# Own products by GpSimd in pairs of steps, rings of six, five states by diagonals, and banks of sums opened by u times D

### What does this kernel compute?

```python
x_dbl = einsum('bld,ed->ble', layernorm(x), W_xproj)        # u = layernorm(x)
delta = softplus(einsum('blr,dr->bld', x_dbl[..., :64], W_dt) + b_dt)
Bm, Cm = x_dbl[..., 64:80], x_dbl[..., 80:96]
h = exp(delta * A) * h + delta * Bm * u                     # for each step l, state n, channel d
y = einsum('bdn,bn->bd', h, Cm)
x = x + y + u * D_param                                     # then x + ffn(layernorm(x))
```

### What does the change do?

GpSimd makes nearly all products of the own half, two runs in one instruction (128x1024, or 128x2x256 in the split part); VectorE keeps three half products at the ends of the split halves. The rings of `hh` and `pp` hold six runs, the gather goes six runs behind the fill. Five states instead of four go by diagonals; each has a place of its own and all are made before the first product. The skip products open the banks of `y` (`start` for a = 0), eight of the sixteen at run 3, the others one by one from run 12 on. Some buffers move into memory that the lead leaves free. Transposes that keep TensorE busy are added in the wait for the lead's second and fourth `du`.

```diff
     PART_OF = [0, 0, 1, 2]
-    WARM_UP, WARM_DELTA, WARM_FFN = 24, 28, 26
+    WARM_UP, WARM_FFN = 24, 26
     WARM_TILES = [0, 8, 4]
...
         made[pool_turn] += 1
-    OWN_DIAG = [3, 6, 9, 12]
+    OWN_DIAG = [2, 5, 8, 10, 13]
     OWN_SCALED = [n for n in range(NS) if n not in OWN_DIAG]
     SECOND = STEPS
-    PROD_BY_DVE = list(range(6, STEPS - SPLIT, 8)) + [SECOND - 3, SECOND - 1, RUNS - 1]
+    units = [(r, 2, 'pool') for r in range(0, STEPS - SPLIT, 2)]
+    for j, count, engine in [(0, 2, 'pool'), (2, 2, 'pool'), (4, 2, 'pool'), (6, 1, 'pool'), (7, 1, 'dve'),
+                             (8, 2, 'pool'), (10, 2, 'pool'), (12, 2, 'pool'), (14, 2, 'dve')]:
+        units.append((STEPS - SPLIT + j, count, engine))
     EARLY, LOW = 3, 2
...
     LEAD_FILLS = 3
-    BEHIND = 3
+    BEHIND = 6
+    RING = 6
+    GATHERED_BY = {SECOND: SECOND - 4, SECOND + 1: SECOND - 2, SECOND + 2: SECOND, SECOND + 3: SECOND, SECOND + 4: SECOND,
+                   SECOND + 5: SECOND + 2, SECOND + 6: SECOND + 2, SECOND + 7: SECOND + 4}
     ABS_BY_DVE = (0,)
...
     AT = dict(
+        warm_delta=28, warm_dut1=10, warm_dut2=0, warm_dut3=10,
         pe_ut0=3, pe_ut1=5, pe_ut2=6, pe_ut3=9, pe_dc0=7, pe_dc1=9, pe_dc2=13, pe_dc3=13, pe_bt=17, pe_z0=19, pe_z1=20,
...
     b_dram = nc.dram_tensor("b_dram", (N_DIRECT, CH), F32).ap()
-    SKIP_FROM = 12
+    SKIP_FROM, SKIP_FIRST = 12, 2
     DIAG_AT = [None, None, 1, 1, 2, 14, 15, 36, 37, 41, 46, 56]
...
         bt = sb("bt", [P, 2, NT, NS])
-        dg = sb("dg", [P, 2, NT, P])
+        dg_more = sb("dg_more", [P, 2, NT, P])
+        dg = [delta[:, LEAD, j].rearrange("p (t q) -> p t q", t=NT) for j in range(ND)] + [dg_more[:, 0], dg_more[:, 1]]
         hh = sb("hh", [P, 4, CH])
...
         hst = sb("hst", [P, STEPS])
+        more = ut[:, LEAD]
+        hh_pairs = [hh[:, 0:2], hh[:, 2:4], more[:, 0:2]]
+        pp_pairs = [pp[:, 0:2], pp[:, 2:4], more[:, 2:4]]
         st6 = sb("st6", [P, 2, NT, 6])
...
                        for k in range(WP)]
-        PROD_BY_POOL = [r for r in range(RUNS) if r not in PROD_BY_DVE]
-        prod_of = [(prod_dve, PROD_BY_DVE.index(r) + 1) if r in PROD_BY_DVE else (prod_pool, PROD_BY_POOL.index(r) + 1)
-                   for r in range(RUNS)]
+        prod_of = []
+        for first, count, engine in units:
+            before = sum(1 for u in units if u[0] < first and u[2] == engine)
+            prod_of += [(prod_dve if engine == 'dve' else prod_pool, before + 1)] * count
+        def hh_of(r):
+            return hh_pairs[r % RING // 2][:, r % 2]
+        def pp_of(r):
+            return pp_pairs[r % RING // 2][:, r % 2]
+        def product_operands(first, count):
+            s, lo, hi = runs[first]
+            n = s // ND
+            per = NS // CG
+            at, wide = first % RING // 2, slice(first % 2, first % 2 + count)
+            rows = cb[:, n // per, n % per * CH + lo:n % per * CH + hi].unsqueeze(1).to_broadcast([P, count, hi - lo])
+            return pp_pairs[at][:, wide, lo:hi], hh_pairs[at][:, wide, lo:hi], rows
         def span(c, g):
...
                 def diagonal(c, j, n):
                     pool.wait_ge(bt_ready, c + 1)
-                    if c == OWN and j >= 2:
-                        pool.wait_ge(fill_done, last_fill_of_diag[j - 2] + 1)
-                    nc.gpsimd.tensor_tensor(lead_dg[:, j] if c == LEAD else dg[:, j % 2], ident[:, :].unsqueeze(1).to_broadcast([P, NT, P]),
+                    if c == OWN:
+                        pool.wait_ge(dsum_ready, ND)
+                    nc.gpsimd.tensor_tensor(lead_dg[:, j] if c == LEAD else dg[j], ident[:, :].unsqueeze(1).to_broadcast([P, NT, P]),
                                             bt[:, c, :, n:n + 1].to_broadcast([P, NT, P]), ALU.mult).then_inc(dg_ready, 1)
                 def direct(k, n, a):
...
                         direct(k, n, a)
-                def product(r):
-                    s, lo, hi = runs[r]
-                    n = s // ND
-                    per = NS // CG
-                    if r == min(q for q in PROD_BY_POOL if runs[q][0] // (ND * per) == n // per):
-                        pool.wait_ge(cb_in[n // per], 16)
-                    pool.wait_ge(step_done, STEPS + r + 1)
-                    if r >= 4:
-                        pool.wait_ge(gather_done, r - 3)
-                    nc.gpsimd.tensor_tensor(pp[:, r % 4, lo:hi], hh[:, r % 4, lo:hi],
-                                            cb[:, n // per, n % per * CH + lo:n % per * CH + hi], ALU.mult).then_inc(prod_pool, 1)
-                for r in range(RUNS):
-                    for j, n in enumerate(OWN_DIAG):
-                        if r == n * ND - 10:
-                            diagonal(OWN, j, n)
-                    if r in PROD_BY_POOL:
-                        product(r)
+                for j, n in enumerate(OWN_DIAG):
+                    diagonal(OWN, j, n)
+                def product(first, count):
+                    last = first + count - 1
+                    pool.wait_ge(cb_in[runs[first][0] // ND // (NS // CG)], 16)
+                    pool.wait_ge(step_done, STEPS + last + 1)
+                    if last >= RING:
+                        pool.wait_ge(gather_done, last - RING + 1)
+                    out, state, rows = product_operands(first, count)
+                    nc.gpsimd.tensor_tensor(out, state, rows, ALU.mult).then_inc(prod_pool, 1)
+                for first, count, engine in units:
+                    if engine == 'pool':
+                        product(first, count)
                 count = [0]
...
                         act.wait_ge(abs_second, k - CG)
-                    nc.scalar.activation(ut[:, LEAD].rearrange("p a t -> p (a t)"), raw[k], ACT.Abs,
+                    nc.scalar.activation(dut[:, LEAD].rearrange("p t d -> p (t d)"), raw[k], ACT.Abs,
                                          accum_out=wsum[:, k + 1:k + 2]).then_inc(abs_second, 1)
...
                     s = runs[r][0]
-                    nc.scalar.activation(hst[:, s:s + 1], hh[:, r % 4, HALF_CH - 1:HALF_CH], ACT.Copy).then_inc(carried, 1)
+                    nc.scalar.activation(hst[:, s:s + 1], hh_of(r)[:, HALF_CH - 1:HALF_CH], ACT.Copy).then_inc(carried, 1)
                 nc.scalar.preload_act_table(ACT.Gelu)
                 def gelu(i, k):
...
                 def lead_dut(a):
-                    pe.wait_ge(du_ready, a + 1)
                     pe.wait_ge(bt_ready, 1)
...
                         pe.wait_ge(dut_ready, a - 1)
+                    if a > 0:
+                        keep_warm(y[:, a % 2], AT[f"warm_dut{a}"])
+                    pe.wait_ge(du_ready, a + 1)
                     for t in range(NT):
...
                         i = nc.tensor.matmul(fill[bank_of(f)][:, t * P:(t + 1) * P], dut[:, c, t, a * P:(a + 1) * P],
-                                             lead_dg[:, j, t] if c == LEAD else dg[:, j % 2, t], start=True, stop=True)
+                                             lead_dg[:, j, t] if c == LEAD else dg[j][:, t], start=True, stop=True)
                     i.then_inc(fill_done, 1)
                 def by_transpose(f, m, a, lo, hi):
                 def skip(q):
-                    t, a = divmod(q, ND)
+                    a, t = divmod(q, NT)
                     if q == 0:
                         pe.wait_ge(skip_dg_ready, 1)
+                        pe.wait_ge(dut_ready, ND + PAIRS)
                     i = nc.tensor.matmul(y[:, t, a * P:(a + 1) * P], ut[:, OWN, a, t * P:(t + 1) * P],
-                                         skip_dg[:, a], start=False, stop=False, skip_group_check=True)
+                                         skip_dg[:, a], start=(a == 0), stop=False, skip_group_check=True)
                     if q == NT * ND - 1:
...
                     for t in range(lo // P, hi // P):
-                        i = nc.tensor.matmul(y[:, t, a * P:(a + 1) * P], pp[:, r % 4, t * P:(t + 1) * P],
-                                             ident[:, :], is_transpose=True, start=(s == 0),
+                        i = nc.tensor.matmul(y[:, t, a * P:(a + 1) * P], pp_of(r)[:, t * P:(t + 1) * P],
+                                             ident[:, :], is_transpose=True, start=False,
                                              stop=(s == STEPS - 1), skip_group_check=True)
...
                 pe.wait_ge(bt_ready, 1)
-                keep_warm(y[:, 1], WARM_DELTA)
+                keep_warm(y[:, 1], AT["warm_delta"])
                 lead_dut(0)
...
                         by_transpose(fill_of_own[r], OWN_SCALED.index(n), a, lo, hi)
+                gathered = [0]
+                def gather_behind(r):
+                    while gathered[0] < GATHERED_BY.get(r, r - BEHIND + 1):
+                        gather(gathered[0])
+                        gathered[0] += 1
                 for r in range(SECOND + EARLY + 2):
                     make_fill(r)
-                    if r >= BEHIND:
```

(53 more changed lines are left out.)

### What does the profiler show before the change?

One profiled execution on the slowest core, in us unless ns is written; L12 is line 12 of the kernel. 1 busy time (PEld: TensorE's weight loads), 2 busy tenths in 40 slices (PEclk: granted clock), 3 DMA queues, 4 the chain that ended last, 5 costly groups with the idle time before them and its releaser, 6 DMA issues.

```text
span 252.2 us, 4545 instructions; the slowest of 8 cores (249.4 to 252.2 us)
## 1 busy us (share of the span) xinstructions
PE 227.1 (90%) x1574; PEld 178.9 (71%) x1574; DVE 210.8 (84%) x360; ACT 197.8 (78%) x337; POOL 144.7 (57%) x159
## 2 busy tenths in 40 slices
PE   5879569999897996989999998988989999999995
PEld 5747468778886995879898786966854455555574
DVE  3569946699999999899999999999986499899431
ACT  2349996889996699999998989988549879875430
POOL 3013796895673653989989899888576300031010
PEclk9999968999999999799999999999999999999999
DMA  7998700002207347930000000000000000001101
GB/s 166 253 319 276 213 1 3 1 5 71 97 1 208 127 165 229 298 143 3 3 3 0 0 3 0 3 0 0 4 1 0 4 0 0 0 3 39 45 32 54
DMA packets 4672, 17.47 MB, mean 69 GB/s; under 512 B 1237, under 2 KB 1493, under 8 KB 2986
## 3 DMA queue, kind: packets, MB, share of 16 engines
q1 hardware_dynamic: 4650, 17.18, 22.1%
HBM read 16.09 MB, written 1.09 MB: 68 GB/s over the span
## 4 chain that ended last, share of the span: by engine, by line
PE 36%; POOL 17%; issue 4%; DVE 3%; POOLq 0%; DVEq 0%
POOL pp L543 16%; PE y L1073 11%; PE aux L1121 10%; PE y L986 5%; DVE hh L1342 2%; PE y L1104 2%; PE dbu L956 2%; PE dbu L1121 1%; PE aux L964 1%; PE dbu L301 1%; PE aux L956 1%; POOL dg L491 1%; PE dbu L1095 1%; PE dbu L1104 1%; PE dbu L964 1%
## 5 line engine op out<-in xcount | busy, mean ns | idle before, releaser
L543 POOL TENSOR_TENSOR pp<-hh,cb 128x512 f32<-128x512 f32 (+1 forms) x62 | 73.4, 1211 | 15.8 <-DVE hh L1342 13.8
L986 PE MATMUL y<-ident,pp 128*128 128x128 f32 x256 | 42.7, 286 | 6.7 <-POOL pp L543 3.7
L665 ACT ACTIVATE w<-delta,neg_a 128x512 f32<-128x512 f32 x64 | 44.2, 710 | 3.3 <-DVE hh L1342 3.3
L1342 DVE TENSOR_TENSOR_SCAN hh<-w,hst,aux 128x512 f32<-128x512 f32 (+1 forms) x40 | 42.9, 1101 | 2.2 <-ACT w L665 0.8
L986 PEld LDWEIGHTS y<-ident,pp 128*128 128x128 f32 x256 | 28.7, 143 | 15.6 <-POOL pp L543 11.2
L1342 DVE TENSOR_TENSOR_SCAN hh<-w,hst,dbu 128x512 f32<-128x512 f32 (+1 forms) x32 | 37.0, 1193 | 0.4 <-issue 0.3
L956 PE MATMUL dbu<-bs,dut 128*128 128x128 f32 x256 | 34.0, 286 | 1.7 <-DVE w L1316 1.2
L956 PEld LDWEIGHTS dbu<-bs,dut 128*128 128x128 f32 x256 | 32.2, 201 | 3.8 <-issue 3.3
L685 ACT ACTIVATE bs<-dut,bt 128x512 f32<-128x512 f32 x48 | 33.7, 709 | 0.0
L665 ACT ACTIVATE w<-dsum,neg_a 128x512 f32<-128x512 f32 x48 | 31.6, 710 | 0.9 <-DVE dsum L1228 0.9
L1073 PE MATMUL y<-w,delta 128*128 128x512 f16 x128 | 28.9, 379 | 0.4 <-DVE delta L1400 0.4
(11 more groups left out here) (177 smaller groups left out, 439.0 us busy)
## 6 DMA issues: line engine op xcount, KB each, us to landing
cb<-in_w_pieces SPq DMA_DIRECT2D x4, 1024.0 KB, 10.0
cb<-c_dram SPq DMA_DIRECT2D x4, 1024.0 KB, 5.6
xl<-in_x_lead SPq DMA_DIRECT2D x4, 256.0 KB, 4.0
xo<-in_x_own SPq DMA_DIRECT2D x2, 512.0 KB, 9.0
hh<-b_dram SPq DMA_DIRECT2D x1, 1024.0 KB, 6.8
work_lead<-in_w_pieces SPq DMA_DIRECT2D x1, 1024.0 KB, 7.1
dsum<-in_w_pieces SPq DMA_DIRECT2D x1, 1024.0 KB, 9.7
xl<-in_w_pieces SPq DMA_DIRECT2D x1, 1024.0 KB, 13.4
```

The source lines that it names most:

```text
L543: nc.gpsimd.tensor_tensor(pp[:, r % 4, lo:hi], hh[:, r % 4, lo:hi], cb[:, n // per, n % per * CH + lo:n % per * CH + hi], ALU.mult).then_i ...
L665: nc.scalar.activation(da[:, g % DA], source, ACT.Exp, scale=neg_a[:, a, n:n + 1]).then_inc(exp_ready, 1)
L986: i = nc.tensor.matmul(y[:, t, a * P:(a + 1) * P], pp[:, r % 4, t * P:(t + 1) * P], ident[:, :], is_transpose=True, start=(s == 0), stop=( ...
L1342: nc.vector.tensor_tensor_scan(hh[:, r % 4, lo:hi], da[:, (STEPS + s) % DA, lo:hi], fill[bank_of(fill_of_own[r])][:, lo:hi], hst[:, s:s + ...
```

### How long did it take before?

| | |
|---|---|
| time, median of 3 runs | 253.88 us (253.83 to 253.89) |
| the profiled execution | 253.99 us, span of its slowest core 252.2 us |
| busy: TensorE, VectorE | 227.1 us (90%), 210.8 us (84%) |
| busy: ScalarE, GpSimd | 197.8 us (78%), 144.7 us (57%) |
| largest line of the chain that ended last | GpSimd's products of the own half, L543, 16% |

### Did it help?

Change in run time: -2.4%.

| | before | after |
|---|---|---|
| time, median | 253.86 us (253.81 to 253.89) | 247.82 us (247.53 to 247.89) |
| ratio | | 0.976 (95% interval 0.9743 to 0.9777) |
| profiled span, slowest core | 252.2 us | 246.0 us |
| to the first scan of the own half | 97.35 | 97.66 |
| the 56 full scans | 72.87 | 65.62 |

The last four lines are read from the timelines of the two slowest cores. The whole gain, and 1 us more, lies in the full scans: 7.25 us shorter, with 0.3, 0.3 and 0.45 us given back elsewhere.

The account below looks back on a forecast made before the run. VectorE and GpSimd, both nearly full in the own-half scan, would each need about 66 us instead of 73, less 1 to 2 us for new waits. 253.9 less about 4.6 gave 249.3 us, range 246.8 to 252.2.

Parts of the forecast that it names:

- almost without a gap: Own half, 97.35 to 170.22 us: VectorE runs 56 full scans and seven full products with hardly any idle time.
- VectorE pays its products in full: Own-half scan: seven full products leaving VectorE cost about 0.59 us each, 4.1 us; 56 scans of 1.18 us remain, 66 us.
- GpSimd keeps up when it works in pairs: Own-half scan: GpSimd takes the seven products; 28 pairs at 2.37 us make about 66 us, like VectorE's scans.
- The strongest way to the other side: Own-half scan: pairs cost 2.67 us, 28 take 75 us, end 3 us later; kernel about 256.5 us; slower 0.10.
- 1 to 2 us lost to new waits: Own-half scan: of the possible 6 us, 1 to 2 go to new waits; deeper rings take up only part of unevenness.
- ScalarE as nearly a limit: Own-half scan: ScalarE loses four scalings of about 0.62 us, 2.5 us, and still has little room.
- the microsecond allowed: After the full scans: the split steps and the products after them keep their length within a microsecond.
- The warm transposes in the lead: Lead, before the own half: the added transposes give at most some tenths of a microsecond.

### Why was the prediction right in sum, and which of its steps were not?

The kernel went from 253.86 to 247.82 us, 6.0 us faster. The prediction had said 249.3, with 246.8 to 252.2 as its range: right in direction and range, 1.5 us short in size. Its sum was looser than that: by its own figures 72.9 us less 66 for the scans leave 6.9, of which it named only the 4.1 of VectorE's products. The rest were waits of VectorE in the kernel before, though it had VectorE running "almost without a gap" there, and it counted 6 in all.

**The main cause, as measured.** The 56 full scans of the own half became 7.25 us shorter (72.87 to 65.62 us on the slowest cores), because VectorE no longer multiplies there (some 4.3 us) and no longer waits (some 3 us). The runs show the two one after the other:

- From 253.86 to 252.01 us with the rings of six, the gather six runs behind, the early diagonals, the new order of the skip products and the warm transposes, while VectorE still made its seven products. On the five cores where TensorE kept its full granted clock the full scans then took 69.83 us: about 3 us of waits were gone; on the other three it fell to 0.72 between 104 and 110 us, and they took 1.0 us more. In the kernel before, TensorE's queue stood up to 1.73 us at a gather that waited for GpSimd, and the fills behind it came late. TensorE's clock is no rival for the whole: it fell to between 0.72 and 0.81 on seven cores of the kernel before, and the eighth, which kept 1.00 there, took only 0.4 to 0.6 us less for its full scans. Which of the five parts ends the waits was not tested.
- From 252.01 to 247.89 us when, on top of that, GpSimd took all the full products, in pairs. That is 4.1 us for seven products; giving them back to VectorE in the changed kernel cost 4.2 us, 5.2 more in the full scans and 1.0 less in the split part.

The fifth diagonal adds nothing: 247.89 us with four, 247.82 with five.

**VectorE pays its products in full: right.** The prediction took 0.59 us for each of seven products, 4.1 us, from VectorE, and 66 us for the scans that stay. The scans took 65.6 us, and the seven products are worth 4.1 to 4.2 us of the kernel.

**GpSimd keeps up when it works in pairs: right, though the full scans did not need the pairs.** The prediction had 2.37 us for a pair, which makes 66 us for 28. A pair took 2.34 us from start to start, two single products 2.48. With single products in the changed kernel the full scans still took 65.62 us, since the rings of six let GpSimd fall behind them; the split part paid, 18.69 us instead of 15.02, and the median time was 253.13 us, 5.3 more. Moved alone in the kernel before, the seven products made it slower, 254.88 us: the full scans took 72.83 us, as long as before, and VectorE waited for what it no longer multiplied. The Trainium skill ("GPSIMD Engine Reference", section 3.1) puts a two-input operation at about 2.6 cycles for an element; at its 1.2 GHz that is an estimate of 1.11 us for 512 elements. The trace agrees: a pair less a single product is 2.34 - 1.24 = 1.10 us, which leaves 0.14 us that each instruction costs beside its elements and that pairing saves.

**The strongest way to the other side**, in the prediction, was a pair at twice the mean of one product, 2.67 us. That mean held the collisions with VectorE's products, 1.65 us where an undisturbed product took 1.24; with those products gone the mean of a pair was 2.37.

**The step that failed: 1 to 2 us lost to new waits.** No wait came in the full scans. VectorE waited for nothing in 65.6 us; the prediction took unevenness as a price of fuller engines, while the deeper rings had already taken away the unevenness that there was. It said that they "take up only part" of it; without them nothing of the gain was left. With rings of four and all else changed the kernel took 254.25 us, since then VectorE and GpSimd waited in turns and four scans took 5.09 us instead of 4.68.

**Also wrong: ScalarE as nearly a limit.** It was busy without a gap and the prediction left it little room, with 2.5 us of scalings less. Giving it four scalings back changed the time by 0.07 us, within the spread of the runs. Its decays ended 1.0 to 6.8 us ahead of the scans, and 0.7 to 4.7 with the four scalings back, so a full engine was not a late one.

**What was given back, within the microsecond allowed.** The split part and the feed-forward part are 0.3 and 0.45 us longer; four gathers instead of two now stand behind the first matmuls of the feed-forward part, 0.87 us instead of 0.44. The split part was 1.0 us shorter with the seven products on VectorE, where GpSimd came to it with 1.2 us of full products left instead of 2.6. It is luck that these losses, with 0.3 us at the start some 1.05 in all, come close to the 1.4 us that the sum took off for waits in the full scans.

**The warm transposes in the lead: no gain on the slowest core.** Its first own scan started at 97.66 instead of 97.35 us. Four of the eight cores did start 2.4 to 2.7 us before the slowest, where one core of the kernel before was 2.2 us ahead; these four are the ones that kept the full clock from 26 to 38 us. Windows of the changed kernel on core 3 and then on core 1 (busy us of TensorE, weight loads, VectorE, ScalarE, GpSimd, then granted clock, DMA share and GB/s):

```profile
32.00:38.00 6.00, 4.48 (x39) 4.14 (x38) 3.58 (x10) 5.61 (x9) 6.00 (x6) 1.00 0.00 0
...
32.00:38.00 6.00, 4.17 (x26) 3.72 (x25) 3.72 (x8) 5.15 (x10) 6.00 (x6) 0.80 0.00 1
```

Core 1 falls to the lower of the two levels (1.2 and 2.4 GHz) for part of this stretch, after TensorE had stood idle for 1.53 us in it; core 3 stood 1.52 us there and kept the higher level, and why is open. The kernel is timed by its slowest core, so in its four executions it kept nothing of this. The full clock is worth something where every core has it: with the seven products given back to VectorE, the one execution in which all eight cores kept it took 250.22 us, the others 251.95 to 252.02. In the profiled executions 35 of 48 cores with the added transposes had a granted clock of 1.00 from 26 to 38 us, and none of 16 without them. That makes the transposes the likely cause, which is not shown, as no run leaves them out alone.

### What carries over to other kernels?

When two engines are both full over a stage, moving work from one to the other can need a receiver that gets cheaper at it, and buffers between them that grow with the larger unit: here the move alone lost about 1 us, without pairs 5.3 of the 6 us were lost, and with rings of the old depth all of it. Ask what each engine waits for and how far ahead it runs, not how full it is: ScalarE, without a gap, could take 2.5 us more, while a TensorE queue with idle time held up the scans because a gather stood ahead of the fills. An expected price for "unevenness" should name a wait that the trace shows. And where the profile names one engine for a wait, look whether that engine's part had long been done: the wait of 0.56 us that it put down to ScalarE was one for a late fill of TensorE.

### What did the runs show that was not expected?

A product of VectorE that reads two buffers in SBUF can be held for as long as GpSimd works without a gap: with single products a half product of VectorE took 2.68 us (2.67 to 2.70 on the eight cores), through four products of GpSimd, where an undisturbed one took 0.40; in the changed kernel the same product took 0.95. The scan, which reads one of its two long inputs from PSUM, kept its pace beside GpSimd: 1.17 us each with GpSimd full. The Trainium skill ("SBUF — State Buffer", section "Who interferes with whom") says that a VectorE instruction with two SBUF inputs contends with a GpSimd instruction that reads SBUF, over a port pair that is locked exclusively. The traces agree on which instructions meet and that one blocks the other; here VectorE was not let in between one GpSimd instruction and the next either, as its product ended 0.28 us after the last of the four.
